# Embedding, linear-attention and ternary FFN tower on one core: where the rounding, the bias rows and a few transposes stand in each engine's order

**Profiler page.** The page is one execution under the profiler, slowest core; times in us unless marked ns, Lnnn a source line. Parts: engine busy times, 40 slices in busy tenths (PEclk is TensorE's granted clock), DMA queues, the critical chain, the costliest instruction groups (busy, mean ns, idle before and its releaser), DMA issues.

```text
span 1680.6 us, 30190 instructions
## 1 busy us (share of the span) xinstructions
PE 1553.9 (92%) x10151; PEld 848.7 (50%) x10213; DVE 1220.0 (73%) x2108; ACT 885.5 (53%) x1871; POOL 731.1 (44%) x1028
## 2 busy tenths in 40 slices
PE   5799999899998999989999899989999899999986
PEld 3345455454554555455554555545555454554553
DVE  5578687686867868677785768768687686868745
ACT  3255464555555565454655545555564555555554
POOL 4317264370824527164360735517264370824423
PEclk9899999999999999999999999999999999999988
DMA  7517264361625426254361634526254361725010
GB/s 270 150 40 180 51 163 114 101 162 35 182 76 140 132 63 174 48 164 114 104 166 35 164 86 129 142 68 164 53 161 116 101 160 37 181 77 126 14 39 25
DMA packets 145233, 189.39 MB, mean 113 GB/s; under 512 B 11904, under 2 KB 104384, under 8 KB 145088
## 3 DMA queue, kind: packets, MB, share of 16 engines
q1 hardware_dynamic: 129672, 137.04, 29.2%
q0 software_dynamic: 15360, 50.34, 12.1%
q10 hardware_dynamic: 56, 0.00, 0.0%
HBM read 123.25 MB, written 64.09 MB: 111 GB/s over the span
## 4 chain that ended last, share of the span: by engine, by line
PE 48%; DVE 23%; issue 12%; ACT 10%; DMA 5%; POOL 2%; SPq 1%; DVEq 0%; POOLq 0%; ACTq 0%
DVE catB L1158 5%; PE mma L265 4%; PE mma L266 4%; PE mma L267 4%; PE mmc L265 4%; PE mmc L266 4%; PE mmc L267 4%; DVE catT L1163 3%; PE sco L265 2%; PE sco L267 2%; PE sco L266 2%; PE mmb L265 2%; PE mmb L266 2%; PE mmb L267 2%; DVE bst L1169 2%
## 5 line engine op out<-in xcount | busy, mean ns | idle before, releaser
L465 POOL TENSOR_SCALAR_AFFINE_SELECT dec<-dec 128x512 f32<-128x512 f32 x64 | 44.1, 689 | 510.0 <-ACT dec L986 509.4
L1158 DVE STREAM_TRANSPOSE catB<-catq 128x512 f32<-128x512 f32 x180 | 198.8, 1105 | 2.3 <-DMA catq<-cat_scr 2.3
L1163 DVE SCALAR_TENSOR_TENSOR catT<-catB,catT 128x512 f16<-128x512 f32 x180 | 167.7, 932 | 29.4 <-ACT catT L937 29.4
L265 PE MATMUL mma<-wt,catT 128*128 128x512 f16 x384 | 149.7, 390 | 5.4 <-DVE qk L1201 2.4
L937 ACT ACTIVATE catT<-catB 128x512 f16<-128x512 f32 x180 | 111.8, 621 | 79.7 <-DVE catB L1158 79.5
L266 PE MATMUL mma<-wt,catT 128*128 128x512 f16 x384 | 149.5, 389 | 0.0
L267 PE MATMUL mma<-wt,catT 128*128 128x512 f16 x384 | 149.0, 388 | 0.0
L265 PE MATMUL mmc<-wt,catT 128*128 128x512 f16 x384 | 146.2, 381 | 2.1 <-DVE catT L1154 2.1
L266 PE MATMUL mmc<-wt,catT 128*128 128x512 f16 x384 | 146.3, 381 | 0.0
L267 PE MATMUL mmc<-wt,catT 128*128 128x512 f16 x384 | 146.2, 381 | 0.0
L420 POOL DMA_INDIRECT cat<-n_L_tok_ngram_table_dram,idx_now x128 | 123.8, 967 | 35.4 <-issue 31.2
(11 more groups left out here) (346 smaller groups left out, 4718.8 us busy)
## 6 DMA issues: line engine op xcount, KB each, us to landing
cat_scr<-cat SPq DMA_DIRECT2D x60, 768.0 KB, 3.5
catq<-cat_scr SPq DMA_DIRECT2D x240, 192.0 KB
cumb<-cum_scr SPq DMA_DIRECT2D x64, 256.0 KB, 3.7
out_dram<-obuf SPq DMA_DIRECT2D x64, 256.0 KB, 2.0
k32T<-in_L_tok_W_dram SPq DMA_DIRECT2D x8, 256.0 KB, 6.6
cat<-n_L_tok_ngram_table_dram,idx_now POOLq DMA_INDIRECT x128, 6.2
vs<-in_L_tok_W_dram SPq DMA_DIRECT2D x4, 256.0 KB, 8.1
cat<-L_tok_unigram_table_dram,idx_now POOLq DMA_INDIRECT x64, 5.6
```

Of the source, the lines that this page charges most:

```text
L265: nc.tensor.matmul(mm, act_hi, w_hi_, start=first, stop=False)
L465: pool.affine_select(out=dec[:, :, :], in_=dec[:, :, :], compare_op=ALU.is_ge, fill=0.0, base=0, pattern=[[0, H], [1, P]], channel_multipl ...
L1158: V.transpose(catB_slot(c, g).rearrange("p (q m i) -> p m q i", q=KD, m=4), catq[:, c % 2, :, g, :].rearrange("p m (j q) -> p m q j", q=KD ...
L1163: V.scalar_tensor_tensor(catT[:, g, 1, :], catB_slot(c, g), SW, catT[:, g, 0, :], ALU.mult, ALU.subtract).then_inc(cat_lo[g], 1)
```

**Old kernel.**

| | us |
|---|---|
| median of 3 runs (1674.79 to 1682.38) | 1678.11 |
| the profiled execution, its own time | 1682.38 |
| span in its profile | 1680.6 |
| TensorE busy (matmuls) | 1553.9 (92%) |
| VectorE busy | 1220.0 (73%) |
| ScalarE busy | 885.5 (53%) |
| GpSimd busy | 731.1 (44%) |

**Reference program.**

```python
def tok(ids):                                   # ids (8, 1024)
    feats = [unigram_table[ids]] + [ngram_table[hash_ngram(windows_n)] for n in (2, 3)]
    out = concat(feats) @ W + b                 # 1536 -> 512
    return out * rsqrt(mean(out * out) + 1e-6) * norm_w

def attn(x):                                    # 4 heads of 128, reference chunks of 64
    q, k, v = silu(x @ Wq), silu(x @ Wk), x @ Wv
    ld = log_sigmoid(x @ Wf)                    # one decay a head and token
    # in a chunk: scores = (q k^T) * exp(cum_i - cum_j), lower triangle, times v
    # between chunks: o += (q * exp(cum)) S;  S = S * exp(tot) + (k * exp(tot - cum))^T v
    return (o * rsqrt(mean(o * o) + 1e-6) * norm_w) @ Wo

def ffn(x):
    alpha = max(mean(abs(weight)), 1e-8); w_q = clip(round(weight / alpha), -1, 1)
    beta = max(max(abs(x)) / 127, 1e-8);  x_q = clip(round(x / beta), -127, 127)
    return (x_q @ w_q.T) * alpha * beta

h = tok(ids)
h = h + attn(layernorm(h))
h = h + ffn(layernorm(h))
```

**Change tried.** Five things change place or size. (1) In the a phase ScalarE rounds tile c - 1 at the end of tile t (t >= 1), where it rounded tile c - 2 near the beginning of tile t (t >= 2); the rounding of c0 - 2 leaves the q phase, since the last tile of the a phase now does it. (2) In the a phase ScalarE computes `mean_square` ahead of `oT_split`, not behind it. (3) In the q phase the transpose of `yq` for c0 - 2 moves on TensorE from behind the output projection to ahead of `v_proj(c0 + 1)`, and ScalarE's copy of it moves ahead of `v_split(c0 + 1)`. (4) The four matmuls of `sums` run ahead of `qk_proj` 5, not behind it. (5) The matmul that adds the bias reads 64 rows of `bias_r` and `sw_rows`, not 128.

```diff
--- before.py
+++ after.py
@@ -65,8 +65,8 @@
         wf32 = sb("wf32", [P, KD, H])
         wffn = sb("wffn", [P, KD, D], bf16)
         bias_hi = sb("bias_hi", [64, D], f16)
-        bias_r = sb("bias_r", [P, D], f16)
-        sw_rows = sb("sw_rows", [P, P], f16)
+        bias_r = sb("bias_r", [64, D], f16)
+        sw_rows = sb("sw_rows", [64, P], f16)
         normt_b = sb("normt_b", [P, D])
         norma = sb("norma", [P, KD])
 
@@ -717,12 +717,12 @@
                 v_proj(b, c0)
                 if prev:
                     on_transpose(b, p3)
+                    yq_transpose(b, p2)
                     pe.wait_ge(h_ok, tiles(b, c0 + 2))
                 v_proj(b, c0 + 1)
                 if prev:
                     pe.wait_ge(st32_ok, states(b, c0))
                     out_proj(b, p3, dcs)
-                    yq_transpose(b, p2)
                 xn_transpose(b, c0 + 3)
                 if prev:
                     pe.wait_ge(out_ok, tiles(b, c0 - 3))
@@ -745,8 +745,8 @@
                 else:
                     fq_transposes(2, KD)
                 qk_proj(b, c0, 4)
+                sums(b, c0)
                 qk_proj(b, c0, 5)
-                sums(b, c0)
                 qk_proj(b, c0, 6)
                 k_transpose(b, c0)
                 qk_proj(b, c0, 7)
@@ -994,10 +994,8 @@
                 v_split(b, c0)
                 if prev:
                     oT_split(b, c0 - 1)
-                    round_y(b, c0 - 2)
+                    xqT_copy(b, c0 - 2)
                 v_split(b, c0 + 1)
-                if prev:
-                    xqT_copy(b, c0 - 2)
                 xn_split(b, c0 + 3)
                 v_split(b, c0 + 2)
                 if prev:
@@ -1033,12 +1031,10 @@
             def a_phase(b, c0, nxt, more):
                 for t in range(TM):
                     c, n = c0 + t, c0 + t + TM
+                    if nxt and t >= 1:
+                        mean_square(b, n - 1)
                     if t >= 1:
                         oT_split(b, c - 1)
-                    if nxt and t >= 1:
-                        mean_square(b, n - 1)
-                    if t >= 2:
-                        round_y(b, c - 2)
                     if nxt and t == 0:
                         cat_split(b, n, 2)
                     act.wait_ge(p32_ok, tiles(b, c))
@@ -1067,6 +1063,8 @@
                         xn_split(b, n - 1)
                     if nxt and t < TM - 1:
                         cat_split(b, n + 1, 1)
+                    if t >= 1:
+                        round_y(b, c - 1)
                     if nxt and t == TM - 1:
                         mean_square(b, n)
```

**Outcome.** The kernel now needs 3.8% more time.

| | before | changed |
|---|---|---|
| median, us | 1680.24 (4 runs, 1674.79 to 1683.32) | 1744.03 (4 runs, 1742.77 to 1745.08) |
| ratio | | 1.0383, 95% interval 1.0352 to 1.0414 |
| span in the profile | 1680.6 | 1743.7 |
| VectorE, ScalarE busy | 1220.0, 885.5 | 1222.5, 886.7 |
| TensorE busy (matmuls) | 1553.9 | 1580.4 |

The changed kernel is 63.8 us slower. The busy times of VectorE and ScalarE are the same to 2.5 us, so these engines do the same work and wait longer between its pieces.

A forecast was written before the change was run, and what follows sets the result against it. TensorE was taken as busy nearly all of the a phase, VectorE close behind. About 3.7 us in each of 15 a phases gave 55 us; 85% of it, +47 us, gave 1725 us, between 1692 and 1746.

The forecast's parts named there:

- The main cause: In the a phase, rounding waits for `binv` ahead of `mean_square` and `oT_split`, delaying VectorE's low half: about 55 us.
- The term per tile: In the a phase, VectorE's low half begins 2.2 us later at one tile, 1.6 us at the next.
- The discount: Over the 15 a phases, 85% of 55 us was taken, since some tiles have more slack: +47 us.
- The rounding ahead of the q phase: Before the q phase, it delays `mean_square` by about 1 us, which slack there should absorb.
- The strongest way to the other side: At six batch starts, earlier `sums` remove 23.5 us of waits and `binv` wait hides: about 1655 us; faster had chance 0.09.

**Why the forecast had the direction and the cause, and was 17 us short.**

The forecast was 1725 us, 47 us slower; the kernel took 1744.03 us, 63.8 us slower.

**The main cause is as forecast.** The forecast said that the moved rounding would stop ScalarE ahead of the split of the attention output, and that VectorE and TensorE would stop behind it. ScalarE rounds y at the end of a tile now, and the rounding needs `binv`, one over the scale of the rounding, which VectorE has last. In the changed kernel ScalarE was idle for `binv` for 114.5 us in 59 waits between 150 and 1680 us; before it was 9.1 us in 16 between 150 and 1600 us. ScalarE takes its instructions in order, so `mean_square` and the high half of `oT` (the transposed attention output, which the output projection multiplies), whose inputs TensorE had ready, stood behind the rounding. VectorE then waited for that high half 53.2 us in 34 waits (2.1 us in 2 before), the masked scores (VectorE's product of the scores and the decays) stood behind it, and TensorE waited for the low half 44.6 us (11.3 before). With the rounding of tiles 1 and 2 alone put back to its old place, behind `oT_split` of the next tile, 46.9 us of the 63.8 came back, and the stretches between the masked scores of tiles 1 and 2 and of tiles 2 and 3 had their old length (236.2 and 240.6 us in 15 groups, 237.4 and 240.1 before). With the rounding moved alone, the kernel before took 35.6 us more (1716.6 us). The two rows of waits, first before and then changed:

```profile
ACT xn L955 <- DVE binv L1263: 9.1, 16, 0.8
DVE oT L1241 <- ACT oT L949: 2.1, 2, 1.2
...
ACT xn L955 <- DVE binv L1261: 114.5, 59, 3.3
DVE oT L1239 <- ACT oT L949: 53.2, 34, 2.0
```

The Trainium skill, "Trainium Architecture — The Big Picture", section "Inside one NeuronCore", says that each engine has its own instruction stream and that the engines synchronize only through semaphores. The trace agrees: in the changed kernel one wait of 2.14 us for `binv` at the head of ScalarE's stream, ended at 882.4 us, held back the three instructions behind the rounding, whose inputs TensorE had ready by 881.3 us.

**The term per tile was right to 0.2 us.** The forecast said 2.2 us at the first tile concerned and 1.6 us at the second. The stretches between masked scores grew by 30.4 / 15 = 2.0 us and 21.2 / 15 = 1.4 us. Most of the 0.2 us is that ScalarE's instructions overlap a little: `mean_square` began 0.63 us after the second part of the rounding, which lasts 0.72 us. The forecast counted `mean_square`'s 0.65 us between the rounding and `oT_split`; with `mean_square` put back behind the split, the changed kernel took 18.9 us less, or 2 x 0.63 us in each of 15 groups.

**The discount's reason failed, and its size was luck.** The forecast took 85% of 55 us, 47 us, on the ground that some tiles have more slack than the two that were read. The tiles repeat: the masked scores of tiles 1 and 2 stood 17.7 or 17.8 us apart in 13 of the 15 groups of the changed kernel (15.7 us in 13 before). Slack that is absent in the two tiles read is absent in nearly all, and the two stretches grew by 51.6 us, 94% of the 55. The rounding of tiles 1 and 2 still gave back no more than 46.9 us when it was put back, for another reason: the stretches around them were 4.9 us longer then than in the changed kernel. The 17 us that the forecast was short are therefore the two things that it had put at nothing: the earlier sums (10.6 us when they alone were put back) and the rest (6.5 us).

**The rounding ahead of the q phase was absorbed only in part.** The forecast put its delay at 1 us a group and left it to slack. It stands before `mean_square` of the last tile there too, and VectorE's wait for what GpSimd makes of that mean square grew. The row of VectorE's waits for it in the kernel before (total us, times, longest us):

```profile
DVE hbuf L1176 <- POOL rms_r L440: 20.9, 15, 1.8
```

The same row in the changed kernel:

```profile
DVE hbuf L1174 <- POOL rms_r L440: 36.9, 15, 2.5
```

That is 1.1 us in each of 15 groups, the size that was forecast, and the stretch from the masked scores of the last tile to VectorE's first piece of v in the next q phase grew by 12.4 us in all. How much the q phase gives back differs: 11.3 us with the rounding moved alone (626.0 to 614.7 us in 15 groups) and 11.5 us with the sums alone put back in the changed kernel, which is nearly all, but 6.1 us, of 13.2, with the rounding of tiles 1 and 2 and the sums put back. This last kernel took 1688.38 us, 6.5 us more than before. It holds the last tile's rounding together with the moved transpose, the moved copy and the 64-row bias. That the rounding is what costs is not shown alone, but the others cost nothing where it can be read: the changed kernel with `mean_square` put back behind the split took 1725.14 us, 8.5 us more than the kernel with the rounding moved alone, and the earlier sums, which it has too, account for 8.6.

**The earlier sums were held to be free, and cost 8.6 to 10.6 us.** The forecast said rightly that they bring no gain, since VectorE reaches the running sums only behind its own split of q: the running sums were issued 32.34 us after the start of the q phase both with and without the move. It did not ask what they cost. TensorE now waits 1.0 us a group for the gates (14.3 us in all), yet that is not the cost either: the wait for the split of q at the end of the phase shrinks with it, from 17.2 to 2.4 us between the changed kernel with the sums back and the changed kernel. The cost lies at the six batch starts in the loop, where the next step behind the write of the running sums came 3.4 to 3.5 us after its issue with the early sums and 2.3 to 2.4 us with the late ones, and the output stores that VectorE waits for stand behind that step. There a 16 KB load of instructions stands in the way of the write: the next step came 1.17 to 1.33 us after the end of that load at all 48 such starts of the eight kernels, and with the early sums the load began 1.0 to 1.6 us after the write was issued, with the late ones within 0.1 us of it (23 of 24). That is read from the records, as no run moved the load alone, and what moved it is not shown. With the sums moved alone, the kernel before took 1690.49 us against 1681.86; with the sums alone put back, the changed kernel took 1733.42 us, 10.6 us less.

**The 64-row bias took nothing away, and takes more of TensorE.** The forecast said that the bias matmul still streams 512 columns. The profile's record of it is 386 to 387 ns long, where it was 379 ns with 128 rows. The Trainium skill, "TensorE: Matmul & The Clock Gate", section "Why this matters for your kernels", says that a single matmul over 32 rows takes the time of one over 128. The records agree with that to 8 ns, for 64 rows, but the place in TensorE's order does not: from the start of the matmul ahead to the start of the one behind it are 432 ns before and 630 ns changed, at all 64 places. TensorE's rows around one of them, before and changed (PEld is the load of the weights):

```profile
845.57 0.10 PEld L585 LDWEIGHTS mmc<-bias_r,sw_rows 128*128 128x128 f16 x1
845.57 0.38 PE L267 MATMUL mmc<-wt,catT 128*128 128x512 f16 x1
845.78 0.38 PE L585 MATMUL mmc<-bias_r,sw_rows 128*128 128x512 f16 x1
846.00 0.22 PE L265 MATMUL sco<-qT,kT 128*128 128x128 f16 x1
...
878.60 0.38 PE L267 MATMUL mmc<-wt,catT 128*128 128x512 f16 x1
878.91 0.09 PEld L585 LDWEIGHTS mmc<-bias_r,sw_rows 64*128 64x128 f16 x1 [0.42 <-issue]
878.91 0.39 PE L585 MATMUL mmc<-bias_r,sw_rows 64*128 64x512 f16 x1
879.23 0.23 PE L265 MATMUL sco<-qT,kT 128*128 128x128 f16 x1
```

With 128 rows the load runs beside the matmul ahead; with 64 it does not. That is 0.2 us at 64 places, 12.7 us of TensorE's time, and yet the kernels that have it are not seen to be longer for it, by the comparison above (8.5 against 8.6 us).

**The strongest way to the other side did not come.** The waits of TensorE for the masked scores at the six batch starts were to vanish with the earlier sums, 23.5 us. They grew to 26.6 us, and with the sums moved alone to 26.7.

**What to carry to other kernels.**

Before a piece of work is moved ahead in an engine's order, compare the time at which its last input comes with the times at which the inputs of everything that it passes come; where it is later, the move turns the difference, and its own length, into a delay of all of them. A piece that looks hidden (`mean_square` behind a wait for TensorE) costs its full length once it stands between a late piece and a needed one. A wait that a move adds on the busiest engine is not its price: see whether a later wait on the same engine shrinks by as much. Where a wait for a small DMA grows without a reason in the program, look at what else the DMA queues carried then, loads of instructions too.

**What was not expected of the hardware.**

The write of the 8 KB of running sums let SyncE go on after 1.5 us in the middle of a batch in every kernel. At the batch starts in the loop it took 2.3 to 2.4 us on average, and 3.4 to 3.5 us when TensorE's four matmuls of the sums stood one projection earlier, though its issue was at the same distance from the start of the phase. A 16 KB load of instructions ran at these starts and nowhere else near the write. With the early sums the last two of the write's 32 packets started only when the load had ended, and in all 48 starts SyncE went on 1.17 to 1.33 us after that end.

A bias matmul with half the rows took 0.2 us more of TensorE's order, not less: 630 ns instead of 432 from the start of the matmul ahead of it to the start of the one behind it, and the load of its weights no longer ran beside the matmul ahead.
